# Delta rule: the transpose of the block inverse taken from a transposition of the corrected inverse up to the last level

## The edit

In the levels 0 to 4 the product that corrects Y and its subtraction are left out. X alone is corrected there; TensorE then transposes the corrected X of each bank into the bank that held the `L_level` product, and ScalarE copies it to Y (`keep_y`), for the next level to read. Level 5 is left as it was. The first transposition, which was there before, now uses the same two functions.

```diff
+            def turn_inverse(b):
+                for j in range(4):
+                    last = nc.tensor.transpose(ps[:, 2 * b, j * P:(j + 1) * P], X[:, b, j, :], ident[:])
+                last.then_inc(y_ps, 1)
+
             def turn_first(i, banks):
                 for b in banks:
                     pe.wait_ge(x0_done, B * i + b + 1)
...
+                    turn_inverse(b)
...
             def join(i, k):
                 for b in range(B):
                     pe.wait_ge(ml_done, level(i, k, b))
-                    if k == 0:
-                        pe.wait_ge(y0_done, B * i + b + 1)
-                    else:
-                        pe.wait_ge(yx_done, level(i, k - 1, b))
+                    pe.wait_ge(y_done, level(i, k, b))
...
-                        last = nc.tensor.matmul(ps[:, 2 * b, to], X[:, b, j, :], bs[:, b, j, :], start=True,
-                                                stop=True)
                         if k < LEVELS - 1:
                             last = nc.tensor.matmul(ps[:, 2 * b + 1, to], bs[:, b, j, :], X[:, b, j, :],
                                                     start=True, stop=True)
+                        else:
+                            last = nc.tensor.matmul(ps[:, 2 * b, to], X[:, b, j, :], bs[:, b, j, :], start=True,
+                                                    stop=True)
                     last.then_inc(yx_ps, 1)
+                if k < LEVELS - 1:
+                    for b in range(B):
+                        pe.wait_ge(yx_done, level(i, k, b))
+                        turn_inverse(b)
...
+            def keep_y(i, k):
+                for b in range(B):
+                    act.wait_ge(y_ps, level(i, k, b))
+                    nc.scalar.activation(flat(Y[:, i % 2, b, :, :]), ps[:, 2 * b, :], ACT.Copy).then_inc(y_done, 1)
+
             def keep_b(i, k):
...
+                if k < LEVELS - 1:
+                    keep_y(i, k + 1)
...
             def join(i, k):
                 for b in range(B):
                     dve.wait_ge(yx_ps, level(i, k, b))
-                    y = flat(Y[:, i % 2, b, :, :])
-                    last = nc.vector.tensor_tensor(y, y, ps[:, 2 * b, :], ALU.subtract)
                     if k < LEVELS - 1:
-                        last = nc.vector.tensor_tensor(flat(X[:, b, :, :]), flat(X[:, b, :, :]),
-                                                       ps[:, 2 * b + 1, :], ALU.subtract)
-                    last.then_inc(yx_done, 1)
+                        x = flat(X[:, b, :, :])
+                        nc.vector.tensor_tensor(x, x, ps[:, 2 * b + 1, :], ALU.subtract).then_inc(yx_done, 1)
+                    else:
+                        y = flat(Y[:, i % 2, b, :, :])
+                        nc.vector.tensor_tensor(y, y, ps[:, 2 * b, :], ALU.subtract).then_inc(yx_done, 1)
```

More of the change, by code:

```diff
@@ L2344, in l2_delta_chunks @@
     (masks_loaded, staged, copied, bmask, summed, turned, st_done, d_ps, d_exp, masked, kq_ps, la_done, t0_done,
-     x0_done, y0_ps, y0_done, ml_done, b_ps, b_sb, yx_ps, yx_done, p1_ps, vd_done, r_done, u_ps, u_sb, o_ps, o_sb,
+     x0_done, y_ps, y_done, ml_done, b_ps, b_sb, yx_ps, yx_done, p1_ps, vd_done, r_done, u_ps, u_sb, o_ps, o_sb,
      sd_ps, s_done, sd_done) = (s.sem(n) for n in (
@@ L2348, in l2_delta_chunks @@
          "decay_logs", "decays_done", "decays_masked", "kk_qk_psum", "l_a_done", "joined0_done", "x0_done",
-         "y0_psum", "y0_done", "l_level_done", "b_psum", "b_sbuf", "yx_psum", "yx_done", "p1_psum", "v_less_done",
+         "y_psum", "y_done", "l_level_done", "b_psum", "b_sbuf", "yx_psum", "yx_done", "p1_psum", "v_less_done",
          "r_done", "u_psum", "u_sbuf", "o_psum", "o_sbuf", "s_psum", "s_done", "s_decayed"))
@@ L2496, in turn_first @@
                     pe.wait_ge(x0_done, B * i + b + 1)
-                    for j in range(4):
-                        last = nc.tensor.transpose(ps[:, 2 * b, j * P:(j + 1) * P], X[:, b, j, :], ident[:])
-                    last.then_inc(y0_ps, 1)
+                    turn_inverse(b)
             def turn_output(t, bank):
@@ L2616, in _ @@
                     keep_o(2 * i - 2)
-                for b in range(B):
-                    act.wait_ge(y0_ps, B * i + b + 1)
-                    nc.scalar.activation(flat(Y[:, i % 2, b, :, :]), ps[:, 2 * b, :], ACT.Copy).then_inc(y0_done, 1)
+                keep_y(i, 0)
                 keep_b(i, 0)
```

## The program it belongs to

```python
def step(S, inp):
    qt, kt, vt, gt, bt = inp
    S = S * jnp.exp(gt)[..., None, None]
    v_new = vt - jnp.einsum('bhk,bhkv->bhv', kt, S)
    S = S + bt[..., None, None] * (kt[..., :, None] * v_new[..., None, :])
    o = jnp.einsum('bhk,bhkv->bhv', qt, S)
    return (S, o)
...
_, o = jax.lax.scan(step, S0, (tm(q), tm(k), tm(v), tm(g), tm(beta)))
```

## Where the time went without the edit

| what | value |
|---|---|
| measured time, median of three | 3775.6 us |
| span of the profiled execution | 3770.1 us |
| TensorE matmul busy, whole span | 3251.6 us (86%) |
| VectorE / ScalarE / GpSimd busy, whole span | 2463.5 / 1971.1 / 1694.2 us |
| stretch 2088 to 2390 us (the four pairs' levels, 302.0 us): TensorE busy | 292.09 us |
| the same stretch: VectorE / ScalarE / GpSimd busy | 184.77 / 93.85 / 147.81 us |
| granted clock of TensorE in that stretch | 0.98 |

### Profiler output for the unedited kernel

One profiled execution on the slowest core, in us unless ns is written; L12 is line 12 of the kernel. 1 busy time (PEld: TensorE's weight loads), 2 busy tenths in 40 slices (PEclk: granted clock), 3 DMA queues, 4 the chain that ended last, 5 costly groups with the idle time before them and its releaser, 6 DMA issues. The chain is left out here.

```text
span 3770.1 us, 55139 instructions
## 1 busy us (share of the span) xinstructions
PE 3251.6 (86%) x16736; PEld 2534.8 (67%) x16736; DVE 2463.5 (65%) x4877; ACT 1971.1 (52%) x3957; POOL 1694.2 (45%) x1293
## 2 busy tenths in 40 slices
PE   5788698479898989988995999788889988998988
PEld 4566576148566666666883899656666666886767
DVE  4687554965577878875557565378778885555554
ACT  3787433333376767764333333277667774334333
POOL 1676221742366667752212544377666762221111
PEclk8899899889899999999998999899999999999989
DMA  2000231333201111103320000110111103332132
GB/s 76 24 31 2 77 110 61 130 103 116 62 22 28 30 30 29 27 4 122 110 80 26 1 1 1 35 33 25 26 29 32 30 7 101 109 103 93 64 98 73
DMA packets 81187, 204.07 MB, mean 54 GB/s; under 512 B 17179, under 2 KB 20379, under 8 KB 80662
## 3 DMA queue, kind: packets, MB, share of 16 engines
q1 hardware_dynamic: 80774, 200.74, 17.1%
q10 hardware_dynamic: 144, 0.07, 0.0%
HBM read 170.86 MB, written 4.69 MB: 47 GB/s over the span
## 5 line engine op out<-in xcount | busy, mean ns | idle before, releaser
L1253 POOL TENSOR_TENSOR probs<-probs,row_inverse 128x640 f32<-128x640 f32 (+7 forms) x640 | 738.9, 1159 | 485.5 <-DVE row_inverse L1279 474.3
L541 PE MATMUL psUp<-xnT_part,weights_part 128*128 128x512 f32 x3456 | 834.8, 391 | 3.3 <-DVE hidden L694 2.5
L541 PEld LDWEIGHTS psUp<-xnT_part,weights_part 128*128 128x128 f32 x3456 | 651.6, 189 | 141.6 <-POOL weights_part L515 3.3
L518 POOL TENSOR_TENSOR weights_part<-weights,weights_part 128x768 fp32r<-128x768 f32 x136 | 250.9, 1848 | 1010.9 <-ACT weights_part L597 1010.9
L1267 DVE TENSOR_REDUCE neg_max<-psS 128x1 f32<-128x640 f32 (+7 forms) x640 | 476.7, 745 | 134.4 <-PE psS L1157 133.8
L1220 ACT ACTIVATE probs<-psS,neg_max 128x640 f32<-128x640 f32 (+7 forms) x640 | 475.5, 743 | 142.5 <-DVE neg_max L1267 124.7
L1294 DVE TENSOR_TENSOR probsT_part<-psT,probsT_part 128x512 fp32r<-128x512 f32 (+1 forms) x960 | 501.9, 550 | 62.6 <-ACT probsT_part L1236 54.1
L1236 ACT ACTIVATE probsT_part<-psT 128x512 fp32r<-128x512 f32 (+1 forms) x960 | 440.7, 491 | 162.3 <-PE psT L1169 154.0
L1190 PE MATMUL psO<-probsT_part,v_parts 128*128 128x512 f32 x1440 | 441.4, 422 | 76.8 <-DVE probsT_part L1294 76.4
L1169 PE MATMUL psT<-ident,probs 128*128 128x128 f32 x2880 | 445.2, 278 | 46.5 <-DVE probsT_part L1294 44.5
L551 PE MATMUL psDown<-hidden_part,weights_part 128*128 128x512 f32 x1728 | 446.5, 395 | 32.7 <-DVE hidden_part L714 32.7
(11 more groups left out here) (315 smaller groups left out, 4842.1 us busy)
## 6 DMA issues: line engine op xcount, KB each, us to landing
gates<-gate_rows SPq DMA_DIRECT2D x136, 512.0 KB, 4.0
weights<-in_l_ffn SPq DMA_DIRECT2D x148, 384.0 KB, 4.4
qk_swapped<-qk_raw SPq DMA_DIRECT2D x384, 64.0 KB, 2.0
bc_broadcast<-bc_rows SPq DMA_DIRECT2D x32, 512.0 KB, 4.4
w_group<-in_l_wgroup SPq DMA_DIRECT2D x16, 384.0 KB, 3.2
q_whole<-q_steps SPq DMA_DIRECT2D x32, 128.0 KB
w_o_group<-in_l_wo SPq DMA_DIRECT2D x16, 256.0 KB, 2.8
rope<-in_l_rope SPq DMA_DIRECT2D x2, 1024.0 KB, 5.3
```

The source lines that it names most:

```text
L518: nc.gpsimd.tensor_tensor(w[1][:, j, :], wt[:, j, :], w[0][:, j, :].bitcast(F32), ALU.subtract).then_inc(w_split, 1)
L541: last = nc.tensor.matmul(psU[:, u % 2, g, :], wp[:, j, g * D + k * P:g * D + (k + 1) * P], xp[:, k, cols(half)], start=n == 0, stop=n == ...
L1253: self.nc.gpsimd.tensor_tensor(self.p[:, n % 4, 0:w], self.p[:, n % 4, 0:w], self.rinv[:, at:at + 1].to_broadcast([P, w]), ALU.mult).then_ ...
```

## A guess before measuring

TensorE was taken to bound the stretch. A gain of 26 us over twenty levels, less 3.5 us of exposed wait and 4 us for the square root, some 19 us, led to 3757 us, range 3749 to 3767 us.

## On the chip

Faster: a run takes 0.66% less time than it did.

The changed kernel takes 3744.57 us (median of four runs, 3742.44 to 3753.79) against 3773.52 us for the kernel before (median of four runs, the three of before and one more). The two medians lie 29.0 us apart. The ratio that the runs give is 0.9934, with a 95% interval from 0.9919 to 0.9949: faster by about 25 us, 19 to 31 us by the interval.

What follows compares the result with a forecast made beforehand.

Steps and rivals of the forecast that it cites:

- TensorE sets the pace of the levels: Middle level of 8.04 us: the next product of L_level and Y starts the moment the last correction ends.
- VectorE's subtractions: In each changed level VectorE loses three subtractions of 0.68 us, claimed to be off the path.
- the price of the square root: Last level, three pairs: root and table loads, about 3 us, between Y copies and B_level evictions; 1.3 us each, 4 in all.
- A level's gain: TensorE, each changed level: 2.68 us of products out, about 1.38 us of transpositions in; gain 1.30 us before waiting.
- a wait of 0.15 to 0.2 us: Level's end: third bank's X about 1.0 us after the products, transpositions fill 0.9; 3 to 4 us in all.
- The hand-off of 0.30 us in its chain: At a level's end, between last product and subtraction of X: 0.30 us, before transposition and copy to Y.
- the first term: TensorE's own gain from products replaced by transpositions: 1.30 us a level, 26 us over twenty levels.
- The way to a slower kernel: Chain does not hide, each level waits 1.6 us more, gain of 1.30 lost, about 3785 us; chance of slower 0.03.

## Afterwards

### Why the prediction was right in direction and too cautious in size

The main cause of the gain is the one that was forecast: TensorE sets the pace of the levels, and a level fell from 8.04 to 6.81 us. The forecast, 3757 us with a range of 3749 to 3767 us, came out some 12 us above the 3744.57 us measured, which lie 4 us below the range. The mechanism held, but for one step that did not move the sum: VectorE's subtractions were taken to be off the path. The steps that put the forecast off are sizes. The starting time of 3775.6 us was some 7 us above the 3768.9 us of fifteen later runs. Of the terms of the sum the price of the square root was the furthest off: put at 4 us, it came to 2.7 us, and to 1.1 us net of a shift of TensorE's clock that the prediction had not in view. A level's gain, put at 1.30 us less a wait of 0.15 to 0.2 us, came to 1.23 us, which is 2 us more over twenty levels.

**That TensorE bounds the levels was right, and it is the main cause.** A level loses twelve products of 0.223 us, 2.68 us, and takes twelve transpositions and a short wait, 1.46 us; 2.68 - 1.46 = 1.22 us. The trace shows a middle level going from 8.04 to 6.81 us, and 24.65 us for the twenty changed levels together. With the removed product put back alone a level took 9.49 us and the kernel 3804.23 us, slower than the kernel before (3768.9 us in the same series). The Trainium skill (FP8 and Floating Point Precision, TensorE Precision Notes) says that a true fp32 product takes four passes through the array. No run here shows passes, and the trace's factor is two: two records and 0.223 us for a product, one record and about 0.11 us for a transposition.

**"VectorE loses three subtractions of 0.68 us a level, off the path" was right of the old order and wrong of the new one.** Before, TensorE did not wait for VectorE between the levels: from 2185 to 2217 us, in pair 1, its matmul stream is busy 32.00 of 32.00 us. In the new order each level ends with X, its transposition and the copy to Y, and X is on the way. With one subtraction a bank, VectorE needs 0.69 us where TensorE delivers a bank every 0.89 us, so it keeps up. With a second subtraction of the same size put back ahead of X's and TensorE's work unchanged, a level took 7.99 us and the kernel 3770.75 us, ratio 1.0003 to the kernel before. So the gain needs both removals. That the sum had the levels nearly right in spite of this was luck: the change made both, and the sum gave the second no worth.

**The gain of a level was sized a little too low.** The prediction took 1.38 us for the transpositions and 0.15 to 0.2 us of wait; they are 1.32 and 0.14 us, 1.46 us together, with two banks' transpositions running while VectorE finishes the third. The hand-off of 0.30 us in its chain was read from a mark that gives ScalarE's idle time ahead of an eviction (0.89 us a bank less 0.60 us), not the way from the products to the eviction. That way is as long here by chance: the last products of the third bank are through at 2197.25 and VectorE's subtraction starts at 2197.56, 0.31 us later. Over twenty levels this and the rounding of the first term are 24.65 us instead of 22.5 us: some 2.2 us of the miss.

**The price of the square root was named rightly and sized too high.** ScalarE's root with two table loads holds up the last level of three pairs, put at 1.3 us each, 4 us in all. Without the root the stretch from the last level's first product to the output projection fell from 7.23 to 6.01 us. But the kernel before had part of this delay already (6.42, 6.43 and 6.13 us), so the change added 0.8, 0.8 and 1.1 us, 2.7 us in all. And in the last pair the time to the next sublayer still fell, from 47.03 to 46.49 us, as the clock of TensorE dropped later there: the twelve products that apply Y there took 2.4 us at a granted clock of 0.53 before and 1.4 us at 1.00 after. This gave back 1.6 us, which the prediction had not in view. Net 1.1 us instead of 4, some 3 us of the miss. On the loads, the Trainium skill (ScalarE: Activation LUTs, What ACT_TABLE_LOAD costs) gives about 1283 ns for one and a drain of about 1380 ns with it, 2.66 us a switch. The trace agrees on the load, 1.28 us, but shows no such drain: two loads, the root and the Exp stand in 3.02 us, from 2206.43 to 2209.45.

**The starting point was some 7 us too high.** The prediction subtracted 18.5 us from the 3775.6 us of three runs. Later runs of the same kernel have their median at 3768.9 us (15 runs). What made the first three longer is not shown; the sublayers that the change doesn't touch scatter by 7.6 us together over six profiles, 3319.4 to 3327.0 us. From 3768.9 us the sublayer's 23.65 us lead to 3745.25 us; the changed kernel, run five more times, took 3745.28 us (3741.86 to 3750.04), so that the agreement to 0.1 us is chance. The forecast of 3757 us was 12 us too high, 5 us from the levels and the root and 7 us from the start, and the low end of the range, 3749 us, was too tight for both.

**The way to a slower kernel did not come about.** The prediction's strongest way to the other side wanted the chain through VectorE, TensorE and ScalarE to cost 1.6 us more a level. The chain is there: it cost 0.14 us a level as written, and about 1.3 us (7.99 us against 6.67 us of TensorE's work) once VectorE had twice the subtractions.

### What to carry to other kernels

Where two matrices that are each other's transposes are carried through a loop on a bound TensorE, an fp32 product can be traded for a transposition, which took half its time here, if the new chain (correct, transpose, copy) stays shorter than what the other banks still have to do. Ask of every engine on that chain how long it takes for a bank against TensorE's time for a bank: 0.69 us against 0.89 us kept the gain, 1.20 us against 0.89 us lost all of it. Work that stands in an engine's order behind the new step (here two table loads) may cost again, so look at where the added instructions land in each queue and how much of the delay was there before; and take the starting time from more runs than three when the gain is under one per cent.

### What the runs showed of the hardware that had not been expected

In some pairs the first level ran at a lower granted clock. Its products of L_level took 4.39 us instead of 2.75 us after TensorE had idled 1.58 us for X, and the level was 1.6 us longer. In the kernel before this fell on pair 3 (11.01 us instead of 9.38), in both profiles of the changed kernel on pair 1 (9.76 instead of 8.13), without the root on pairs 1 and 2, and with the product or the subtraction put back on none of the three; the idle time ahead was there in the other pairs as well. In pair 0, where the idle time was 2.6 to 2.8 us and the granted clock was 0.50 already ahead of the products (2095.00 to 2098.00 in the kernel before), they took 4.0 to 4.2 us in every profile. This is pair 1 of the changed kernel:

```profile
2164.53 0.42 PEld L2496 LDWEIGHTS ps<-ident,X 128*128 128x128 f32 x4 [1.58 <-DVE X L2683]
...
2164.91 4.39 PEld L2522 LDWEIGHTS ps<-Y,L_level 128*128 128x128 f32 x24
```

Busy time and granted clock (PEclk) of the same stretch, with the head of the view, which holds for the views below as well:

```profile
core 0: us, PE busy (x) PEld busy (x) DVE busy (x) ACT busy (x) POOL busy (x), PEclk, DMA share, GB/s
2163.00:2164.90 1.90, 0.46 (x4) 0.38 (x4) 1.90 (x2) 0.00 (x0) 0.92 (x1) 1.00 0.00 0
2164.91:2168.20 3.29, 3.29 (x20) 3.29 (x19) 3.25 (x6) 1.19 (x2) 1.27 (x1) 0.57 0.00 0
```

At 1.00 the clock is the upper level, 2.4 GHz; 0.57 is mostly the lower one, 1.2 GHz, after the stretch with 0.46 us of matmul in 1.90 us. Why the clock fell in one pair and not in another is not shown. The same view of the end of the last pair, first of the kernel before:

```profile
2388.00:2391.20 3.20, 1.92 (x15) 1.70 (x14) 2.32 (x5) 0.00 (x0) 0.00 (x0) 1.00 0.00 0
2391.20:2393.60 2.40, 2.35 (x12) 2.38 (x12) 0.00 (x0) 0.00 (x0) 0.00 (x0) 0.53 0.00 0
```

and then of the changed kernel:

```profile
2365.60:2368.60 3.00, 1.68 (x14) 1.51 (x13) 2.32 (x5) 0.00 (x0) 0.00 (x0) 1.00 0.00 0
2368.60:2370.00 1.40, 1.39 (x13) 1.40 (x13) 0.00 (x0) 0.00 (x0) 0.00 (x0) 1.00 0.00 0
```

The twelve products of the first `solve` took 2.4 us at the low clock before and 1.4 us at the high one after. Such pieces of 1 to 2 us fall differently in each program and are as large as what the root added to one pair (0.8 to 1.1 us).
